# A language-model tower on one Trainium2 core: the gate of the experts rebuilt, and the pole products moved to VectorE

## The chip, the cores and the metric

The kernel runs on one core of one Trainium2 chip. The metric is the device time of one execution in microseconds (us), the median of the runs that are shown. The engines are named as in the profile: PE (TensorE; PEld is its weight load), DVE (VectorE), ACT (ScalarE), POOL (GpSimd), SP (SyncE, which here only issues DMAs). The profile gives each stretch the TensorE clock that was granted, 1.00 for 2.4 GHz and 0.50 for 1.2 GHz.

## The reference

The input is 4 x 2048 token ids; the stream is h, 4 x 2048 x 64, float32. Five phases follow one another:

1. Embedding: rows of three tables, small projections with gelu, a layer norm.
2. Four state-space layers. In each: layer norm, a convolution of the 64 channels with a kernel K made of 64 complex poles a channel (`K = 2*real(einsum(Cd, exp(dtA*arange(L))))`), gelu, a mixing `z = Wout @ y + bout`, and `h = h + z1*sigmoid(z2)`.
3. Mixture of 8 experts: `w = softmax(mean over batch of x @ Wr + br)`, two layers with batch norm and relu for each expert, `y = sum_e w_e * (h_e @ Wo_e + bo_e)`. Here x is the layer norm of h.
4. Attention with a sigmoid, 8 heads. 5. A routed MLP over the upper half of the tokens.

## The kernel before, in words

Every phase is a block of five hand-written programs, one for each engine, that meet through semaphores; a block ends when all five have ended. The order of the instructions in a program is fixed by hand, and an instruction that waits holds everything behind it on its engine. The tokens stand as 64 tiles of 128 (`TILES`), a tile's tokens on the 128 partitions.

**State-space layers** (`state_space_layers`). A layer has three stages.
- States: 32 pairs of channels in 4 groups. For a group PE makes the states (`into_state`, L1201), DVE turns, scans and turns them back (`states`, L1042 to L1068, nine kinds of operation), PE convolves within a chunk (`within`, L1215) and adds what the states bring (`out_of_state`, L1225), and ACT applies gelu (L921). PE's `out_of_state(g)` waits for DVE's `states(g)`, and DVE's `states(g)` for PE's `into_state` of the same group.
- Mixing: 8 blocks of 8 tiles. PE turns y and multiplies by Wout, ACT takes the sigmoid (L935), DVE multiplies (L1139), adds to the stream `hs` (L1143) and, except in the last layer, takes the statistics of each tile (`bn_stats`, L1074). In layers 0 and 1 DVE also reduces the turns of the poles two layers on (`fractions`).
- Layer norm, not after the last layer: DVE makes the variance (`spread`, to L1086), ACT takes the root, DVE the reciprocal (L1090) and the shift (L1092); ACT and DVE normalise two quarters of the tiles each. `chunk_turns` stands between the variance and the reciprocal in layers 0 and 1.

The powers of the poles for the next layer are made beside the states: ACT takes sines and cosines in four quarters (`trigonometry`), POOL multiplies up the decays of a quarter (`multiply_up`, a copy and seven small products, L206 and L211) and multiplies sines and cosines by them (`products`, L220, 128x2032 elements). After the fourth quarter DVE makes the factors of the next layer (`pole_factors`, L1007 to L1028), waiting for `powers_ok`.

The stream before the first layer was stored to DRAM (`parked_resid`) since its place in SBUF (`all_resid`) serves as scratch. SP loads the Toeplitz tiles (`toep`, L853) through the layers; after the last group it brings the parked stream back into `u` (L855), and DVE adds it to `hs` in one operation (L1163), which ends the block.

**Gate of the experts** (`expert_mixture`, first block). SP issues 43 small loads of weights. DVE takes the layer norm over all tiles at once (L60, L64, L66, L68, L74: five passes over 128x4096), waiting for the loads ahead of the root. PE turns x in eight blocks of four tiles (L1542), ACT copies them out (L1433), PE makes the logits of 16 chunks (L1548, 64 records), DVE the softmax (L1497 on). The weights of the experts are turned (L1560) into one PSUM bank, copied twice (ACT L1440, DVE L1525), spread over partitions by 16 matmuls (L1569) with ACT's copies (L1445) from two banks, and multiplied with the biases (L1576). The second block is the experts themselves.

## Time and profile before

| | us |
|---|---|
| median of 3 runs | 2695.14 (2691.23 to 2699.23) |
| profiled execution, its own time | 2694.35 |
| its span | 2692.6 |
| PE busy | 2334.2 |
| ACT busy | 1415.8 |
| DVE busy | 869.4 |
| POOL busy | 265.7 |

The span runs from the first to the last instruction; 1.75 us of the execution's own time lie around it. Attention takes the stretch from about 905 to 2500 us with PE busy throughout; the change does not touch it. The state-space layers lie from 166.8 to 632.8 us and the gate from 632.8 to 715.8 us. There the engines wait for one another by turns, so shares over the whole span say little, and stretches and timelines are read instead. In a timeline a bracket gives the idle time of the engine before the instruction and what ended it.

### The profile page before, as it was taken

The numbers are of one execution on the slowest core, as the hardware profiler recorded it, in microseconds if no ns is written. First come the engines' busy times: TensorE is split into PE (matmuls) and PEld (weight loads), VectorE is DVE, ScalarE is ACT, GpSimd is POOL, SyncE is SP. The second block draws the span as 40 slices with busy tenths as digits, with TensorE's granted clock in tenths as the row PEclk, the third lists the DMA queues.
The fourth block names the chain that finished last, engine by engine and source line by source line (L and its number), as shares of the span: only waits on it lengthen the run. The fifth ranks groups of instructions, "written<-read, shape, count | busy, mean of one in ns | idle before, by whom it ended". The sixth has DMA issues, their size and how long they took to land. (4 is left out here: it accounts for less than half of the span.)

```text
span 2692.6 us, 39537 instructions
## 1 busy us (share of the span) xinstructions
PE 2334.2 (87%) x16583; PEld 1031.6 (38%) x16583; DVE 869.4 (32%) x1498; ACT 1415.8 (53%) x1823; POOL 265.7 (10%) x233
## 2 busy tenths in 40 slices
PE   4647595864796999999999999999999999999676
PEld 3447484763323333333333333333333333333232
DVE  7777989787257000100000100000100000000355
ACT  7643636333344555555555555555555555555332
POOL 7516263200000000000000000000000000000020
PEclk9765777776697999999999999999999999999888
DMA  4320111111000000000000000000000000000001
GB/s 65 32 71 25 41 45 37 33 40 50 1 1 14 1 1 1 1 1 1 1 1 1 1 1 1 1 1 1 1 1 1 1 1 1 1 1 1 5 0 31
DMA packets 57586, 34.50 MB, mean 13 GB/s; under 512 B 21022, under 2 KB 55558, under 8 KB 57158
## 3 DMA queue, kind: packets, MB, share of 16 engines
q1 hardware_dynamic: 54342, 27.05, 3.6%
q0 software_dynamic: 3072, 4.98, 1.8%
q8 instruction: 129, 2.11, 0.3%
q14 instruction: 43, 0.35, 0.0%
HBM read 27.56 MB, written 4.46 MB: 12 GB/s over the span
## 5 line engine op out<-in xcount | busy, mean ns | idle before, releaser
L1950 ACT ACTIVATE sigmoid_attention_sig<-sigmoid_attention_ps_s 128x1024 f32<-128x1024 f32 x1024 | 965.5, 1029 | 692.8 <-PE sigmoid_attention_ps_s L1900 692.8
L1913 PE MATMUL sigmoid_attention_acc<-sigmoid_attention_sig,sigmoid_attention_v 128*64 128x512 f32 x4096 | 928.6, 595 | 0.0
L1913 PEld LDWEIGHTS sigmoid_attention_acc<-sigmoid_attention_sig,sigmoid_attention_v 128*64 128x64 f32 x4096 | 278.3, 137 | 515.7 <-issue 421.7
L1900 PE MATMUL sigmoid_attention_ps_s<-sigmoid_attention_y_hi,sigmoid_attention_x_hi 64*128 64x512 f16 x2048 | 391.6, 379 | 0.7 <-DVE sigmoid_attention_v L1982 0.7
L1900 PE MATMUL sigmoid_attention_ps_s<-sigmoid_attention_y_lo,sigmoid_attention_x_hi 64*128 64x512 f16 x2048 | 388.5, 376 | 0.0
L1900 PE MATMUL sigmoid_attention_ps_s<-sigmoid_attention_y_hi,sigmoid_attention_x_lo 64*128 64x512 f16 x2048 | 388.5, 376 | 0.0
L1959 DVE TENSOR_SCALAR sigmoid_attention_y_hi<-sigmoid_attention_ps_p 128x512 f16<-128x512 f32 x64 | 44.2, 691 | 829.2 <-PE sigmoid_attention_ps_p L1856 829.2
L1900 PEld LDWEIGHTS sigmoid_attention_ps_s<-sigmoid_attention_y_hi,sigmoid_attention_x_hi 64*128 64x128 f16 x2048 | 99.1, 93 | 350.3 <-issue 206.9
L1966 DVE TENSOR_SCALAR sigmoid_attention_v<-sigmoid_attention_ps_p 128x512 f32<-128x512 f32 x48 | 33.2, 691 | 494.3 <-PE sigmoid_attention_ps_p L1873 494.3
L2062 POOL MEMSET routed_mlp_w<- 128x512 f32 x1 | 0.5, 524 | 1897.0 <-POOLq L1839 1897.0
L1900 PEld LDWEIGHTS sigmoid_attention_ps_s<-sigmoid_attention_y_hi,sigmoid_attention_x_lo 64*128 64x128 f16 x2048 | 99.8, 94 | 121.1
L1900 PEld LDWEIGHTS sigmoid_attention_ps_s<-sigmoid_attention_y_lo,sigmoid_attention_x_hi 64*128 64x128 f16 x2048 | 100.7, 95 | 60.6
L1201 PE MATMUL state_space_layers_ps_s<-streams_u,tate_space_layers_turned 128*64 128x64 f32 x1024 | 44.0, 262 | 73.8 <-DVE streams_u L1105 71.3
L1225 PE MATMUL state_space_layers_ps_y<-ate_space_layers_carried,poles_powers 64*128 64x64 f32 x1024 | 85.0, 341 | 23.4 <-DVE ate_space_layers_carried L1068 23.4
L1225 PEld LDWEIGHTS state_space_layers_ps_y<-ate_space_layers_carried,poles_powers 64*128 64x128 f32 x1024 | 82.3, 252 | 25.9 <-DVE ate_space_layers_carried L1068 25.2
L921 ACT ACTIVATE streams_y<-state_space_layers_ps_y 128x512 f32<-128x512 f32 x32 | 31.2, 1078 | 107.8 <-PE state_space_layers_ps_y L1225 107.7
L1186 PE MATMUL state_space_layers_ps_j<-all_ident,poles_powers 128*128 128x128 f32 x256 | 42.5, 310 | 52.1 <-PEq L452 49.6
L1215 PE MATMUL state_space_layers_ps_y<-streams_u,state_space_layers_toep 128*128 128x64 f32 x512 | 80.1, 331 | 3.3 <-DMA state_space_layers_toep<-kernel_rows 3.1
L1659 ACT ACTIVATE expert_mixture_h<-expert_mixture_ps,expert_mixture_fold 128x512 f32<-128x512 f32 x64 | 46.4, 774 | 63.4 <-PE expert_mixture_ps L1609 63.4
L1215 PEld LDWEIGHTS state_space_layers_ps_y<-streams_u,state_space_layers_toep 128*128 128x128 f32 x512 | 77.9, 244 | 4.7 <-DMA state_space_layers_toep<-kernel_rows 3.3
L493 POOL DMA_INDIRECT embed_tokens_rows<-in_rows,embed_tokens_index x64 | 75.1, 1173 | 20.8 <-issue 19.2
L211 POOL TENSOR_TENSOR state_space_layers_decay<-state_space_layers_decay 128x8 f32<-128x8 f32 (+6 forms) x84 | 75.6, 900 | 12.0
(424 smaller groups left out, 2339.6 us busy)
## 6 DMA issues: line engine op xcount, KB each, us to landing
state_space_layers_toep<-kernel_rows SPq DMA_DIRECT2D x32, 512.0 KB, 4.2
parked_resid<-all_resid SPq DMA_DIRECT2D x1, 2048.0 KB, 7.2
streams_u<-parked_resid SPq DMA_DIRECT2D x1, 2048.0 KB, 7.8
out_h<-end_turned SPq DMA_DIRECT2D x8, 256.0 KB, 3.2
embed_tokens_rows<-in_rows,embed_tokens_index POOLq DMA_INDIRECT x64, 4.1
streams_w_in<-in_L_attn_Wout SPq DMA_DIRECT2D x8, 32.0 KB, 3.0
streams_b_left<-in_L_attn_bout SPq DMA_DIRECT2D x1, 256.0 KB, 4.9
kernel_rows<-state_space_layers_krow SPq DMA_DIRECT2D x16, 7.9 KB, 1.4
```

The lines of the kernel that those rows point to most:

```text
L211: on.tensor_tensor(out[:, :, done + 1:done + 1 + more], out[:, :, 1:1 + more], over_last(out[:, :, done], more), ALU.mult)
L493: nc.gpsimd.indirect_dma_start(out=rows[:, t % (RING * GROUP), :], out_offset=None, in_=A["rows"], in_offset=bass.IndirectOffsetOnAxis(ap= ...
L1186: last = nc.tensor.transpose(dst[:, q, :], powers[:, l % 2, h * HP + q, ri, :], ident[:, :])
L1201: last = nc.tensor.matmul(ps_s[h % 2][par * D:(par + 1) * D, q, ri, :], turned[:, h % SLOTS, ri, q, par * D:(par + 1) * D], u[:, 2 * (h * ...
L1215: last = nc.tensor.matmul(ps_y[g % 2][i % 2][:, half * HP + i // 2, :], toep[:, n % TOEPS, i, :], u[:, 2 * h * HP + i, :], start=half == 0 ...
L1225: last = nc.tensor.matmul(ps_y[g % 2][par][:, q, :], powers[side, l % 2, g * GP + q, ri, :], carried[side, g % 2, q, ri, :], start=False, ...
L1659: last = nc.scalar.activation(h1[:, s % 2, a, :], ps1[s % 2][:, a, :], ACT.Relu, bias=fold[:, 2 * a, 1, q:q + 1], scale=fold[:, 2 * a, 0, ...
L1900: last = nc.tensor.matmul(ps_s[u % SLOTS][:, h, :], xs[rows, t * P:(t + 1) * P], ys[rows, n % 2, :], start=part == 0, stop=part == 2)
L1913: last = nc.tensor.matmul(acc[h * D:(h + 1) * D, :], v[:, b % 2, j, 2 * hp + h, :], sig[:, u % RING, h, :], start=j == 0 and hp == 0, stop ...
L1950: nc.scalar.activation(sig[:, u % RING, :, :], ps_s[u % SLOTS][:, :, :], ACT.Sigmoid, scale=SCALE / (X_UP * Y_UP)).then_inc(sig_ok, 1)
L1959: nc.vector.tensor_scalar(y_hi[:, n % 2, :], ps_p[:, :], Y_UP / (X_UP * M_UP), None, ALU.mult)
L1966: nc.vector.tensor_scalar(v[:, t // CHUNKS % 2, t % CHUNKS, :, :].rearrange("p h f -> p (h f)"), ps_p[:, :], 1.0 / (X_UP * M_UP), None, AL ...
```

## The change

- Products (`products`, L220) go from POOL to DVE, between the groups of `states`: in layers 1 and 2 the first stands ahead of group 0, then one each ahead of groups 1 and 2, and the last after group 3; in layer 0 they stand ahead of groups 2 and 3 (one each), and two after group 3. POOL keeps `multiply_up`; for each quarter it waits until the product of the one before has read the decays (`powers_ok`), and DVE waits for the decays (`decay_ok`).
- `chunk_turns` of layers 0 and 1 goes ahead of the mixing.
- Last layer: SP brings the parked stream back behind the fourth Toeplitz load, into the half of `powers` that layer 3 does not use (`ew.back`); DVE adds `hs` to it into `resid` ahead of the mixing; the mixing adds its blocks to `resid`, takes the statistics (eight `bn_stats` a block), and makes scale and shift (`ew.rows`). Turned y and gates of that layer stand in the Toeplitz buffer.
- SP loads the experts' weights (43 loads) at the end of the state-space block.
- Gate: x is normalised in eight groups of eight tiles, ordered so that both halves of a chunk come together; DVE takes six groups with two operations each, ACT two with eight small ones each. The logits of four chunks are made as soon as their groups are turned. The turned weights have two PSUM banks and the spread ones four, with the copies shared by ACT (even) and DVE (odd). The folding of the second batch norm into the weights goes behind the softmax, and the sum of the biases behind that.

```diff
-    def products(self, e, on, l, i, decay):
-        e.wait_ge(self.trig_ok, l * self.QUARTERS + i + 1)
+    def products(self, dve, l, i, decay):
+        nc = self.nc
+        dve.wait_ge(self.trig_ok, l * self.QUARTERS + i + 1)
+        if l:
+            dve.wait_ge(self.decay_ok, (l - 1) * self.QUARTERS + i + 1)
         here = self.powers[:, l % 2, self.part(i), :, 1:]
         size = decay[:, :, 1:].unsqueeze(2).broadcast_to([P, self.PER, 2, P - 1])
-        on.tensor_tensor(here, here, size, ALU.mult).then_inc(self.powers_ok, 1)
+        nc.vector.tensor_tensor(here, here, size, ALU.mult).then_inc(self.powers_ok, 1)
...
+class ExpertWeights:
+        store = pw.powers[:, 0].rearrange("p q r k -> p (q r k)")
+        at = [0]
+        def take(n):
+            at[0] += n
+            return store[:, at[0] - n:at[0]]
+        self.back = take(TILES * D)
...
+        sp.wait_ge(self.zeroed, 1)
+        for k in range(3):
+            sp.dma_start(self.bo[32 * k:32 * k + E, :], ffn["bo"]).then_inc(self.loaded, 16)
+        sp.wait_ge(self.loaded, self.COUNT)
...
@@ state_space_layers: sync @@
-            sp.wait_ge(S["y_mm"], LAYERS * GROUPS)
-            sp.dma_start(u[:, :, :].rearrange("p d t -> p (d t)"), dram_resid.rearrange("p t d -> p (t d)")).then_inc(S["back"], 16)
-            sp.wait_ge(S["back"], 16)
+                    if in_last(l) and h == TOEPS:
+                        sp.wait_ge(S["y_mm"], l * GROUPS)
+                        sp.dma_start(ew.back, dram_resid.rearrange("p t d -> p (t d)")).then_inc(ew.returned, 16)
+            ew.load(sp, A)
...
@@ gpsimd @@
             for l in range(LAYERS - 1):
                 for i in range(pw.QUARTERS):
+                    if l or i:
+                        pool.wait_ge(pw.powers_ok, (l + 1) * pw.QUARTERS + i)
                     pw.multiply_up(pool, nc.gpsimd, l + 1, pw.part(i), decay[:, :, :])
-                    pw.products(pool, nc.gpsimd, l + 1, i, decay[:, :, :])
-                    pool.drain()
+                    pool.nop().then_inc(pw.decay_ok, 1)
                 if l + 2 < LAYERS:
                     pool.wait_ge(S["y_mm"], (l + 1) * GROUPS)
                     for i in range(pw.QUARTERS):
                         pw.turns_aside(pool, l + 2, i)
+            pool.wait_ge(S["y_mm"], (LAYERS - 1) * GROUPS)
+            nc.gpsimd.memset(ew.bo, 0.0).then_inc(ew.zeroed, 1)
...
@@ vector @@
             for l in range(LAYERS):
+                following = l + 1 < LAYERS
+                if l and following:
+                    pw.products(dve, l + 1, 0, decay[:, :, :])
                 states(l, 0)
                 if l == 0:
                     pw.chunk_turns(dve, 1)
...
                     split_bias()
                     dve.drain()
                     dve.nop().then_inc(S["bias_ok"], 1)
+                elif following:
+                    pw.products(dve, l + 1, 1, decay[:, :, :])
                 states(l, 1)
+                if following:
+                    pw.products(dve, l + 1, 2 if l else 0, decay[:, :, :])
                 states(l, 2)
+                if l == 0:
+                    pw.products(dve, l + 1, 1, decay[:, :, :])
                 states(l, 3)
-                if l + 1 < LAYERS:
+                if l == 0:
+                    pw.products(dve, l + 1, 2, decay[:, :, :])
+                if following:
+                    pw.products(dve, l + 1, 3, decay[:, :, :])
                     pole_factors(l + 1, flat[:, 2 * N:3 * N])
+                if l + 2 < LAYERS:
+                    pw.chunk_turns(dve, l + 2)
+                if not following:
+                    dve.wait_ge(ew.returned, 16)
+                    nc.vector.tensor_tensor(flat, ew.back, hs[:, :, :].rearrange("p t d -> p (t d)"), ALU.add)
+                    dve.drain()
                 for k in range(BLOCKS):
                     dve.wait_ge(S["gate_ok"], l * BLOCKS + k + 1)
                     for a in range(2):
-                        here = gate[:, k % 2, :, a, :]
+                        here = gates[in_last(l)][:, k % 2, :, a, :]
                         last = nc.vector.tensor_tensor(here, z_bank(k, a)[:, :, 0:D], here, ALU.mult)
                     last.then_inc(S["z_read"], 1)
                     dve.drain()
                     t = slice(BT * k, BT * (k + 1))
-                    nc.vector.tensor_tensor(hs[:, t, :].rearrange("p t d -> p (t d)"), hs[:, t, :].rearrange("p t d -> p (t d)"),
-                                            gate[:, k % 2].rearrange("p j a d -> p (j a d)"), ALU.add).then_inc(S["added"], 1)
+                    stream = hs if following else resid
+                    nc.vector.tensor_tensor(stream[:, t, :].rearrange("p t d -> p (t d)"), stream[:, t, :].rearrange("p t d -> p (t d)"),
+                                            gates[in_last(l)][:, k % 2].rearrange("p j a d -> p (j a d)"), ALU.add).then_inc(S["added"], 1)
                     dve.drain()
-                    if l + 1 == LAYERS:
-                        continue
-                    statistics(hs, BT * k, BT)
+                    statistics(stream, BT * k, BT)
                     if l + 2 < LAYERS:
                         if 1 <= k <= pw.QUARTERS:
                             pw.fractions(dve, l + 2, k - 1)
-                if l + 1 < LAYERS:
-                    spread()
-                    if l + 2 < LAYERS:
-                        pw.chunk_turns(dve, l + 2)
-                    scales(l)
+                spread()
+                scales(l)
+                if following:
                     for mine in (0, 2):
...
@@ expert_mixture, gate @@
+        ORDER = [k + h * NB // 2 for k in range(NB // 2) for h in range(HB)]
+        ASIDE = (1, 5)
...
@@ scalar @@
+                act.wait_ge(ew.loaded, ew.COUNT)
+                act.wait_ge(S["eps_ok"], 1)
+                nc.scalar.activation(sd2, sd2, ACT.Sqrt, bias=bn_eps[:, :])
+                act.wait_ge(S["vec_tr"], 1)
+                nc.scalar.activation(vec[:, :, :], ps_v.rearrange("p (v q) -> p v q", q=PAIRS), ACT.Copy).then_inc(S["vec_ok"], 1)
+                for i in range(3):
+                    nc.scalar.activation(sd[:, i, :], stage("v", i), ACT.Sqrt, bias=bn_eps[:, :])
+                act.drain()
+                act.nop().then_inc(S["sd_ok"], 1)
+                def normalise(k):
+                    for t in range(4 * k, 4 * k + 4):
+                        for a in range(2):
+                            last = nc.scalar.activation(x[:, t, a, :], r_t[:, t, a, :], ACT.Identity, scale=scale_t[:, t, a:a + 1], bias=shift_t[:, t, a:a + 1])
+                    last.then_inc(S["x_aside"], 1)
+                normalise(ORDER[ASIDE[0]])
+                for i, k in enumerate(ORDER):
+                    if i == 1:
+                        normalise(ORDER[ASIDE[1]])
+                    act.wait_ge(S["xt_mm"], i + 1)
+                    nc.scalar.activation(xT[:, k * BLK:(k + 1) * BLK], ps_x[i % 2][:, :], ACT.Copy).then_inc(S["xt_sb"], 1)
...
+                    nc.scalar.activation(wT16[:, k * BLK:(k + 1) * BLK], ps_t[k % 2][:, :], ACT.Copy).then_inc(S["wt_16"], 1)
+                for n in range(0, 4 * PAIRS, 2):
+                    k, q = divmod(n, PAIRS)
+                    act.wait_ge(S["wb_mm"], n + 1)
+                    nc.scalar.activation(wb[:, q, k * BLK:(k + 1) * BLK], ps_b[n % 4][:, :], ACT.Copy).then_inc(S["wb_even"], 1)
...
@@ vector @@
+                for i, k in enumerate(ORDER):
+                    if i in ASIDE:
+                        continue
+                    nc.vector.tensor_tensor(x[:, unit(k), :, :], r_t[:, unit(k), :, :], over_last(scale_t[:, unit(k), :], D), ALU.mult)
                     dve.drain()
+                    nc.vector.tensor_tensor(x[:, unit(k), :, :], x[:, unit(k), :, :], over_last(shift_t[:, unit(k), :], D), ALU.add).then_inc(S["x_own"], 1)
...
                 dve.nop().then_inc(S["soft_ok"], 1)
+                nc.vector.reciprocal(sd2, sd2)
                 for k in range(4):
+                    dve.wait_ge(S["wt_16"], k + 1)
+                    nc.vector.tensor_copy(wT[:, k * BLK:(k + 1) * BLK], ps_t[k % 2][:, :]).then_inc(S["wt_sb"], 1)
+                for n in range(1, 4 * PAIRS, 2):
+                    k, q = divmod(n, PAIRS)
+                    dve.wait_ge(S["wb_mm"], n + 1)
+                    nc.vector.tensor_copy(wb[:, q, k * BLK:(k + 1) * BLK], ps_b[n % 4][:, :]).then_inc(S["wb_odd"], 1)
+                for j in range(2):
+                    nc.vector.tensor_tensor(g2[j], g2[j], sd2[:, j], ALU.mult)
+                dve.drain()
+                for j in range(2):
+                    nc.vector.tensor_tensor(w2[j], w2[j], g2[j], ALU.mult)
+                dve.wait_ge(S["bias_mm"], 1)
+                nc.vector.tensor_tensor(bo, bo, ps_y[0:ROWS, 0, :], ALU.add).then_inc(S["bo_ok"], 1)
...
@@ tensor @@
+                own = aside = 0
+                for i, k in enumerate(ORDER):
+                    if i in ASIDE:
+                        aside += 1
+                        pe.wait_ge(S["x_aside"], aside)
+                    else:
+                        own += 1
+                        pe.wait_ge(S["x_own"], own)
+                    if i >= 2:
+                        pe.wait_ge(S["xt_sb"], i - 1)
+                        last = nc.tensor.transpose(ps_x[i % 2][:, j * P:(j + 1) * P], x[:, 4 * k + j, :, :].rearrange("p a d -> p (a d)"), ident[:, :])
+                    if i == 3:
+                        pe.wait_ge(S["vec_ok"], 1)
+                    if i >= 3 and i % 2:
+                        logits = (i - 3) // 2
+                        pe.wait_ge(S["xt_sb"], i - 1)
+                        for c in range(4 * logits, 4 * logits + 4):
+                            for h in range(HB):
+                                a = h * SEQ + c * P
+                                nc.tensor.matmul(ps_l[:, c, :], xT[:, a:a + P], wr, start=h == 0, stop=h == HB - 1)
+                for c in range(CHUNKS - 4, CHUNKS):
+                    for h in range(HB):
+                        a = h * SEQ + c * P
+                        last = nc.tensor.matmul(ps_l[:, c, :], xT[:, a:a + P], wr, start=h == 0, stop=h == HB - 1)
...
+                    if k >= 2:
+                        pe.wait_ge(S["wt_sb"], k - 1)
+                        last = nc.tensor.transpose(ps_t[k % 2][:, j * P:(j + 1) * P], parts[:, 4 * k + j, :], ident[:, :])
+                for n in range(4 * PAIRS):
+                    k, q = divmod(n, PAIRS)
+                    if q == 0:
+                        pe.wait_ge(S["wt_16"], k + 1)
+                    if n >= 4:
+                        if n % 2:
+                            pe.wait_ge(S["wb_odd"], (n - 4) // 2 + 1)
+                        else:
+                            pe.wait_ge(S["wb_even"], (n - 4) // 2 + 1)
+                    nc.tensor.matmul(ps_b[n % 4][:, :], sel16[:, q, :], wT16[:, k * BLK:(k + 1) * BLK], start=True, stop=True).then_inc(S["wb_mm"], 1)
+                pe.wait_ge(S["wt_sb"], 4)
```

## Rows read from the trace of the kernel before

**Rows 1.** States, layers 0 (end), 1, 3: us, busy PE PEld DVE ACT POOL, PEclk.
```profile
222.40:261.30 38.90, 38.79 (x320) 38.01 (x320) 30.69 (x40) 3.94 (x4) 18.95 (x13) 0.50 0.05 15
321.00:383.10 62.10, 57.53 (x673) 55.41 (x673) 55.23 (x62) 24.53 (x29) 42.07 (x28) 0.72 0.15 44
555.40:605.40 50.00, 47.01 (x673) 45.22 (x673) 38.46 (x44) 13.73 (x18) 0.00 (x0) 0.88 0.19 54
```

**Rows 2.** The pole products of layer 0 on VectorE (ns min/median/max).
```profile
L220 DVE TENSOR_TENSOR poles_powers<-poles_powers,streams_u x4: 2272/2273/2276, 56.0 to 62.6; 128x2032 f32<-128x2032 f32 x4
```

**Rows 3.** Timeline (start us, us, engine), VectorE beside GpSimd, layers 0 and 2.
```profile
201.43 4.59 DVE L1110 CAST tate_space_layers_b_part<-streams_b_left 128x512 bf16<-128x512 f32 x1
...
471.47 4.49 POOL L220 TENSOR_TENSOR poles_powers<-poles_powers,state_space_layers_decay 128x2032 f32<-128x2032 f32 x1
471.55 0.68 DVE L1043 TENSOR_TENSOR all_resid<-state_space_layers_ps_s,state_space_layers_g_im 128x512 f32<-128x512 f32 x1
472.33 4.19 DVE L1045 TENSOR_TENSOR all_resid<-all_resid 128x512 f32<-128x512 f32 x1
...
476.72 8.38 POOL L211 TENSOR_TENSOR state_space_layers_decay<-state_space_layers_decay 128x8 f32<-128x8 f32 x7
```

**Rows 4.** Timeline, `out_of_state` of layers 0, 1 (groups 2, 3) and 2 (group 3).
```profile
222.48 7.09 PE L1225 MATMUL state_space_layers_ps_y<-ate_space_layers_carried,poles_powers 64*128 64x64 f32 x64 [9.30 <-DVE ate_space_layers_carried L1068]
...
362.44 5.06 PE L1225 MATMUL state_space_layers_ps_y<-ate_space_layers_carried,poles_powers 64*128 64x64 f32 x64 [1.11 <-DVE ate_space_layers_carried L1068]
...
375.97 7.09 PE L1225 MATMUL state_space_layers_ps_y<-ate_space_layers_carried,poles_powers 64*128 64x64 f32 x64 [1.45 <-DVE ate_space_layers_carried L1068]
...
497.01 6.37 PE L1225 MATMUL state_space_layers_ps_y<-ate_space_layers_carried,poles_powers 64*128 64x64 f32 x64 [2.42 <-DVE ate_space_layers_carried L1068]
```

**Rows 5.** Timeline, VectorE from the variance to the scales, layers 1 and 2.
```profile
420.68 0.23 DVE L1086 SCALAR_TENSOR_TENSOR state_space_layers_stat<-state_space_layers_stat 128x64 f32<-128x64 f32 x1
...
423.83 0.55 DVE L1090 RECIPROCAL state_space_layers_stat<-state_space_layers_stat 128x64 f32<-128x64 f32 x1
...
537.09 0.55 DVE L1090 RECIPROCAL state_space_layers_stat<-state_space_layers_stat 128x64 f32<-128x64 f32 x1 [0.42 <-ACT state_space_layers_stat L902]
```

**Rows 6.** Timeline, the mixing: two blocks of layer 2, first of layer 3.
```profile
530.01 0.73 DVE L1139 TENSOR_TENSOR all_resid<-state_space_layers_ps_y,all_resid 128x256 f32<-128x256 f32 x2
...
532.65 0.74 DVE L1139 TENSOR_TENSOR all_resid<-state_space_layers_ps_y,all_resid 128x256 f32<-128x256 f32 x2
...
612.19 0.76 DVE L1139 TENSOR_TENSOR all_resid<-state_space_layers_ps_y,all_resid 128x256 f32<-128x256 f32 x2 [13.95 <-ACT all_resid L935]
```

**Rows 7.** Timeline, the gate of the experts from its start to the first expert.
```profile
632.87 4.42 DVE L60 TENSOR_REDUCE gate_stat<-all_resid 128x64 f32<-128x4096 f32 x1 [0.32 <-PEq L838]
...
669.06 11.24 PE L1548 MATMUL gate_ps_l<-expert_mixture_wr,expert_mixture_xT 128*128 128x8 f32 x64 [0.69 <-ACT expert_mixture_xT L1433]
...
681.86 0.28 DVE L1497 SCALAR_TENSOR_TENSOR gate_lg<-gate_ps_l,expert_mixture_br 128x128 f32<-128x128 f32 x1
...
686.53 1.09 PE L1560 MATMUL gate_ps_t<-all_ident,gate_parts 128*96 128x128 f32 x4 [4.85 <-DVEq L1520]
...
715.78 3.79 PE L1609 MATMUL expert_mixture_ps<-expert_mixture_xT,expert_mixture_w 64*128 64x512 f32 x8 [1.05 <-PEq L1372]
```

**Rows 8.** Groups by line: busy us, mean ns; durations used for the gate.
```profile
L1433 ACT ACTIVATE expert_mixture_xT<-gate_ps_x 128x512 f32<-128x512 f32 x8 | 4.5, 597 | 7.5 <-PE gate_ps_x L1542 7.5
L1569 PE MATMUL gate_ps_b<-gate_wT,gate_sel 96*128 96x512 bf16 x16 | 8.7, 611 | 3.0 <-ACT expert_mixture_wb L1445 1.5 <-DVE gate_wT L1525 1.5
L1486 DVE RECIPROCAL expert_mixture_sd<-expert_mixture_sd 128x512 f32<-128x512 f32 x1 | 3.4, 3353 | 0.1
```

**Rows 9.** Timeline: one engine's small tiles, and the last weight loads issued.
```profile
537.98 10.71 ACT L907 ACTIVATE streams_y<-streams_hs,state_space_layers_stat 128x64 f32<-128x64 f32 x32 [0.92 <-DVE state_space_layers_stat L1092]
...
652.41 1.18 SPq L1406 DMA_DIRECT2D expert_mixture_bo<-in_L_ffn_bo  x3
```

**Rows 10.** DMA issues: KB, us to landing.
```profile
parked_resid<-all_resid SPq DMA_DIRECT2D x1, 2048.0 KB, 7.2
```

254 lines of the change are left out of this document (104 added, 150 removed).

## The prediction

> **What bounds the kernel now.** I read the slices of the span first: outside attention, where PE is busy throughout and nothing changes, no engine is full, so the waits decide. Then I read the stretches of the state stages [rows 1], then the timeline inside them [rows 3, 4], and last the timeline from the end of the layers to the first expert [rows 5 to 7].
>
> In the state stages DVE and PE take turns. DVE is busy 55.2 of 62.1 us in layer 1, but 38.5 of 50.0 in layer 3, which has the same groups and no work on POOL [rows 1]. The difference is in single operations: while POOL has a product of 4.49 us under way, DVE's L1045, two inputs in SBUF, lasts 4.19 us, and it ends about when the product does; L1043, one input in PSUM, lasts 0.68 in the same moment [rows 3]. In layer 0 a cast, one of three alike of which the others last 0.43, takes 4.59 [rows 3]. So each of POOL's 12 products can cost DVE up to 4 us. PE follows DVE: in layer 0 it waited 9.3 us for group 1 [rows 4], and the whole second half then ran at a granted clock of 0.50, the lower level of 1.2 GHz, with PE busy 38.8 of 38.9 us [rows 1]. In layer 1 it waits only 1.11 and 1.45 us for groups 2 and 3 [rows 4].
>
> The gate is one chain: 632.9 to 681.9 us up to the logits' first reader, to 686.5 for the softmax, to 715.8 for the spread weights and the biases' sum [rows 7]. Nothing of it lies beside other work.
>
> **Products on DVE, layers 1 and 2.** Removed: the blocking. Added on DVE: one product of 2.27 us [rows 2] ahead of groups 0, 1 and 2, and one after group 3, which with `pole_factors` and `chunk_turns` fits between the last `out_of_state` and the first gate, in layer 3 6.8 us (605.4 to 612.2 [rows 1, 6]). Layer 3's 50.0 us and three products are 56.8: if DVE alone set the pace, layer 1 would gain 5.3 of its 62.1 us. But what it can gain at PE's clock of now is what PE waits for DVE: once group 0 is past, 1.11 and 1.45 us, 2.5 in all [rows 4]; the rest is PE's own chain, `within(1)` and its neighbours at the lower clock. DVE does come that early: a group without blocking takes about 10 us (50.0 less some 3 for PE's first states and 7 for its last `out_of_state`, over four), with a product 12.3, against a mean of 13 now ((62.1 - 3 - 7)/4). In layer 2 PE waits 2.42 us ahead of group 3 [rows 4] and DVE's gain is again 0.7 a group with the same start: 3.1 us. Bounds for each: 0, if the first product's wait for its sines eats it, and 5.3.
>
> Waits added: DVE's product waits for sines (ACT) and for decays (POOL), and behind it stands a group of `states`, for which PE waits. POOL waits for the product before, with the next `multiply_up` behind; that takes 8.4 us beside a busy DVE [rows 3], with its copy and gaps about 9.1, and DVE wants the product 10 us after the one before. It just fits. The last product of layer 0 follows its neighbour directly, so DVE stands about 5 us there, in cover.
>
> **Layer 0.** The cast loses 4.2 us [rows 3], and group 1 of that layer loses a blocking of the same size: it ends at about 213.9 instead of 222.4, and PE's chain of `out_of_state`, `within` and states, all at 0.50, begins there [rows 4]. The two products on DVE (ahead of groups 2 and 3) are hidden behind this chain of 38.9 us. PE paces it, so the gain carries through. If the clock rose to 1.00 after the first two parts (14 us at 7.09 each), the rest of 25 us would halve until DVE paced: about 17 us in all. From the other side only the cast's 4.2. I take 8.5. Against this, POOL's turns of layer 2 now start while DVE is in `pole_factors`, and DVE may reach the mixing 3 us late, which it half makes up: -1.5. Net 7.0.
>
> **`chunk_turns`.** In layers 0 and 1 it stands between variance and reciprocal: 420.9 to 423.8, 2.9 us; without it, in layer 2, DVE waits 0.42 for the root [rows 5]. Gain 2.5 us in layer 1, and 2.2 in layer 0 (the same operations without a gap of 0.3): 4.7; ahead of the mixing it lies in the same 7 us of cover (in layer 0 it helps to make DVE late, counted above).
>
> **End of layer 3.** The stream's return (2 MB, 7.2 us on the way out [rows 10]) is moved ahead of four Toeplitz loads on SP's queue. They have at least 10 us each to their reader: 0. If they were late: +8. The 43 weight loads issue in 20.8 us (632.8 to 653.6 [rows 9]) behind the last Toeplitz load, so they end about 606; their first reader is at 636: 0. DVE's addition over 128x4096 (4.4 us, as L60 [rows 7]) goes from the end to the 14 us in which DVE waits for the first gate [rows 6]. In exchange the mixing slows from about 2.1 us a block (632.9 - 4.7 - 612.2, over 7.6) to 2.64, the interval that layer 2 shows with statistics [rows 6]: 612.2 + 7 x 2.64 is 630.7 for the last block, and 5.1 us on (532.65 to 537.09 and two small operations) the scales are ready [rows 5, 6]. With the block's end the gate starts at 636.3 instead of 632.8: 3.5 lost.
>
> **Gate, to the logits.** Gone: five passes of 4.4 us, the wait for loads, the root. From the new start: ACT folds the variances (1.7 us), normalises its first group in 8 operations of 0.335 (10.71/32 [rows 9]) to 4.4, copies (0.60 each [rows 8]) to 5.0, and normalises its second to 7.7. DVE's six groups are ready from 1.5 to 8.8 us. PE turns groups 0 to 2 behind ACT, group 3 at 8.3. From there PE paces: five groups at 0.85 and four batches of logits. These are 11.24 us for all 64 records [rows 7], about 12 if wholly at 0.50 and 7.2 at 1.00. Sum 8.3 + 4.3 + 11.2: 23.8, less than 1 of it hidden; I take 23. Now this point is 47.4 after the start, so 24.4 gained; bounds 18 to 29, by the clock.
>
> **Gate, the rest.** DVE no longer waits for the 8 bias products: 1.5 gained. Softmax unchanged, 4.6. The tail now takes 29.3 us [rows 7]. New: DVE's reciprocal of 3.35 us [rows 8] comes first and holds its first copy, for which PE's third turn waits, so the turns end 6.4 us after the softmax instead of 10.2. The 16 spreads are 8.7 us of PE [rows 8], now without gaps: 15.1. But DVE's last odd copy, four small products and the biases' sum hold the last matmuls, which overlapped before: from 17.5 on, 9 us as now. Sum 26.5: 2.8 gained; bounds 0 and 6.
>
> **Sum.** Layers 7.0 + 2.5 + 3.1, `chunk_turns` 4.7, gate 24.4 + 1.5 + 2.8 - 3.5 = 25.2: 42.5 us. From the profiled execution's own 2694.35, which lies 0.8 below the median: 2652. Embedding, experts, attention and MLP have the same instructions: 0.
>
> **A rule against the trace.** The rows say that a POOL product holds DVE's operations with two inputs in SBUF, and a cast, entirely and PSUM-reading ones not at all [rows 3]. The Trainium skill (GPSIMD Engine Reference, Key points) says the same of the shared interface: contention with instructions that have two SBUF inputs. It therefore speaks against this change as well, since the product is such an instruction on DVE and `multiply_up` goes on beside it; that is rival 3 below. Its table of elementwise cost (3.1) puts 2293 against 4497 ns for 2048 elements; by it twelve products are 27.5 us of DVE, by [rows 2] 27.3.
>
> **Rivals.** 1, *PE's clock recovers*: with shorter gaps PE stays at 1.00 in the layers. For it: layer 3, granted 0.88, without POOL's work [rows 1]. Against: each product is itself a new gap of 2.3 us for PE, and layer 0 stayed at 0.50 through 39 busy us [rows 1]. Layers 15.5 + 5.3 + 5.3, the rest as in the sum (4.7 + 25.2), and 2 more from logits at the higher level: 58, 2636. Chance 0.22.
> 2, *PE paces the layers, the blocking was free*: nothing from the products, only `chunk_turns` and a gate at its lower bound of 23: 2694.35 - 28, 2666. For it: PE busy 57.5 of 62.1 us in layer 1 [rows 1]. Against: 9.3 us of waiting in layer 0 [rows 4]. Chance 0.17.
> 3, *the chain of decays becomes the bound*, the slower side: POOL's `multiply_up`, 8.4 us beside DVE [rows 3], is held further by products and denser groups. Past 10 us a quarter each of nine chained quarters makes DVE wait: 9 x (X - 10). It takes away the gain at X = 14.7 and makes the kernel slower by over 0.3% from 15.6; at 16, 2706. Against: DVE was as dense in the 8.4 us measured. Chance 0.03.
> 4, *the early return starves the Toeplitz loads and the gate waits for its weights*, so that all lies within 0.3% of before (8 us): chance 0.01.
>
> **How the numbers follow.** The forecast has 0.57: 2652, its own range 2644 to 2660. The range for 8 in 10 takes in half of rival 1 and nearly all of 2: 2635 to 2667. Faster by over 0.3% (8 us, about what a measurement tells here): 0.57 + 0.22 + 0.17 = 0.96; same 0.01; slower 0.03.
>
> **What would show it.** L220 twelve more times on DVE at 2.3 us, and L1045 at 0.7 throughout; layer 0's last `out_of_state` ending 8 us earlier; layer 1's states in 59.5 us; nothing between L1086 and L1090; the gate's start at 619 (636.3 less 17.3 for layers and `chunk_turns`), its logits 23 us on, and 54 us for all of it. Wrong: DVE idle for POOL or ACT ahead of L220, a state stage over 62 us, PE waiting for `toep` in layer 3, or logits later than 30 us.

## The result and the profile after

The changed kernel takes 2676.91 us in the median of 4 runs against 2697.18 before; the ratio is 0.9927, interval 0.9906 to 0.9949. Forecast were 2652 us and a range of 2635 to 2667: faster it is, by 20 us and not by 42.5. Over all executions of the two kernels that were made for this study it is 25 us: 2697.2 (median of 99) against 2672.2 (of 19).

The profiled execution of the changed kernel is the slowest of its four (2685.7, span 2684.0), so I took four more profiles of it and three of the kernel before, and compare stage by stage. The states of a layer end with PE's last `out_of_state`, every other stage where the next one begins; all in us, means over the profiles:

| stage | before (4) | after (5) | difference | forecast |
|---|---|---|---|---|
| embedding | 169.5 | 175.4 | +5.9 | 0 |
| states, layer 0, with what leads to them | 92.0 | 80.4 | -11.6 | -8.5 |
| mixing and norm, layer 0 | 59.0 | 69.0 | +10.0 | -0.7 |
| states, layer 1 | 61.9 | 61.9 | 0 | -2.5 |
| mixing and norm, layer 1 | 59.9 | 61.5 | +1.6 | -2.5 |
| states, layer 2 | 63.5 | 60.7 | -2.8 | -3.1 |
| mixing and norm, layer 2 | 51.8 | 50.7 | -1.1 | 0 |
| layer 3 | 77.2 | 80.6 | +3.4 | +3.5 |
| gate | 83.3 | 55.2 | -28.1 | -28.7 |
| the rest | 1977.3 | 1978.2 | +0.9 | 0 |

Outside the embedding the profiles say 2526.0 against 2498.3, a gain of 27.7. The four of before lie from 2519.7 to 2531.8 there and the five of the changed kernel from 2495.0 to 2502.1, so this gain is clear of the spread, and a difference of 1 or 2 us in one stage is not. The gate and layer 3 came as forecast, the layers before did not, and the embedding is 6 us longer in these profiles with the same instructions.

Stretches of the changed kernel (us, busy PE, PEld, DVE, ACT, POOL, PEclk): layer 0's second half of the states, its mixing and norm, layer 1's states, and the gate up to the logits. The first and third answer to [rows 1].

```profile
228.90:262.40 33.50, 31.51 (x320) 30.80 (x320) 27.89 (x25) 7.89 (x8) 9.99 (x24) 0.65 0.06 17
262.40:331.40 69.00, 31.53 (x340) 23.98 (x338) 64.14 (x139) 36.87 (x79) 14.70 (x13) 0.75 0.09 24
331.40:393.50 62.10, 57.73 (x673) 55.90 (x673) 52.02 (x60) 24.33 (x29) 11.35 (x24) 0.72 0.15 44
649.80:675.95 26.15, 21.19 (x98) 20.25 (x99) 11.72 (x35) 13.14 (x31) 4.99 (x7) 0.50 0.00 1
```

Layer 0 now recovers from 0.50 to 0.65 and VectorE waits less; then VectorE is busy 64.1 of 69.0 us in the mixing. Layer 1's states last what they lasted at the same clock of 0.72, although POOL's products no longer block VectorE: L1124, which is L1045 of before, lasts 0.69 us in each of the four groups. POOL's small multiplications still hold it a little; beside them L1125 lasts 1.11 instead of 0.68 us and the scan L1132 2.98 instead of 2.29. VectorE's timeline over the end of layer 0's states shows why the mixing comes late:

```profile
256.36 2.28 DVE L224 TENSOR_TENSOR poles_powers<-poles_powers,state_space_layers_decay 128x2032 f32<-128x2032 f32 x1 [0.16 <-issue]
263.10 2.27 DVE L224 TENSOR_TENSOR poles_powers<-poles_powers,state_space_layers_decay 128x2032 f32<-128x2032 f32 x1 [4.46 <-POOLq L213]
265.41 1.77 DVE L1086 COPY state_space_layers_cdz<-poles_cols 64x32 f32<-64x32 f32 x1
...
282.36 0.42 DVE L1237 TENSOR_TENSOR all_resid<-state_space_layers_ps_y,all_resid 128x256 f32<-128x256 f32 x1
```

```profile
263.12 9.57 POOL L145 TENSOR_TENSOR poles_powers<-poles_kk,poles_cols 128x1024 f32<-128x1024 f32 x4 [0.17 <-issue]
```

Two products with a wait of 4.46 us for the decays between them, and then a copy of 64x32 that lasts 1.77 us where it takes 0.2 in layer 1 (four in 0.80). Here the four take 7.33 us: POOL's four turns (L145) lie beside them. VectorE reaches the first block at 282.4, 19.9 us after PE's last `out_of_state`; before it was 7.6. In layer 1, which the forecast left out, the same turns meet the end of `pole_factors`:

```profile
393.28 0.68 DVE L1101 TENSOR_TENSOR state_space_layers_g_im<-state_space_layers_cdw,poles_cosine 128x512 f32<-128x512 f32 x1
393.88 2.38 DVE L1102 TENSOR_TENSOR all_resid<-state_space_layers_cdw,poles_sine 128x512 f32<-128x512 f32 x1
396.19 2.38 DVE L1103 TENSOR_TENSOR all_resid<-state_space_layers_cdw,poles_sine 128x512 f32<-128x512 f32 x1
398.49 2.10 DVE L1104 COPY state_space_layers_rho<-poles_rho 128x480 f32<-128x480 f32 x1
...
406.36 0.41 DVE L1237 TENSOR_TENSOR all_resid<-state_space_layers_ps_y,all_resid 128x256 f32<-128x256 f32 x1
```

PE's waits for VectorE, against [rows 4]: 4.97 us in layer 0 (9.30 before), and in layer 1 a wait of 2.33 for group 0 (1.68 before), behind the first product, which in turn waited 1.73 us for ScalarE:

```profile
228.93 0.48 PE L1318 MATMUL state_space_layers_ps_y<-ate_space_layers_carried,poles_powers 64*128 64x64 f32 x2 [4.97 <-DVE ate_space_layers_carried L1147]
...
346.33 0.48 PE L1318 MATMUL state_space_layers_ps_y<-ate_space_layers_carried,poles_powers 64*128 64x64 f32 x2 [2.33 <-DVE ate_space_layers_carried L1147]
```

The gate starts at 649.8; 15.1 of it is the embedding, so it is 634.7 against the 619 of the forecast. PE in it, against [rows 7]:

```profile
651.33 1.11 PE L1606 MATMUL gate_ps_x<-all_ident,gate_x 128*128 128x128 f32 x4 [1.20 <-DVE gate_x L1520]
654.47 1.97 PE L1606 MATMUL gate_ps_x<-all_ident,gate_x 128*128 128x128 f32 x8 [2.02 <-ACT gate_x L1492]
658.17 1.08 PE L1606 MATMUL gate_ps_x<-all_ident,gate_x 128*128 128x128 f32 x4 [1.74 <-ACT expert_mixture_xT L1500]
659.05 3.42 PE L1616 MATMUL gate_ps_lv<-poles_powers,expert_mixture_xT 128*128 128x8 f32 x16
...
680.98 0.45 PE L1633 MATMUL gate_ps_t<-all_ident,gate_parts 128*96 128x128 f32 x1 [3.70 <-DVEq L1569]
...
705.46 1.22 PE L1686 MATMUL expert_mixture_ps<-expert_mixture_xT,poles_powers 64*128 64x512 f32 x2 [1.05 <-PEq L1461]
```

### The profile page after: what moved, and what is told of

Read it like the earlier page. It is cut to its first block and busy times, and to the rows that moved or that the text cites. A ratio compares the mean times of both kernels' runs of the same rounds, so it can differ in the third digit from the quotient of the medians.

```text
span 2684.0 us, 39649 instructions
## 1 busy us (share of the span) xinstructions
PE 2356.1 (88%) x16583; PEld 1049.2 (39%) x16583; DVE 886.1 (33%) x1588; ACT 1418.9 (53%) x1835; POOL 183.1 (7%) x222
## 3 DMA queue, kind: packets, MB, share of 16 engines
HBM read 27.56 MB, written 4.46 MB: 12 GB/s over the span
## 5 line engine op out<-in xcount | busy, mean ns | idle before, releaser
L1318 PE MATMUL state_space_layers_ps_y<-ate_space_layers_carried,poles_powers 64*128 64x64 f32 x1024 | 78.6, 323 | 16.8 <-DVE ate_space_layers_carried L1147 16.8
L1318 PEld LDWEIGHTS state_space_layers_ps_y<-ate_space_layers_carried,poles_powers 64*128 64x128 f32 x1024 | 76.0, 235 | 18.9 <-DVE ate_space_layers_carried L1147 17.9
L1294 PEld LDWEIGHTS state_space_layers_ps_s<-streams_u,tate_space_layers_turned 128*64 128x64 f32 x1024 | 41.2, 174 | 71.5 <-DVE streams_u L1185 69.1
```

Source lines behind the costliest of these rows:

```text
L1294: last = nc.tensor.matmul(ps_s[h % 2][par * D:(par + 1) * D, q, ri, :], turned[:, h % SLOTS, ri, q, par * D:(par + 1) * D], u[:, 2 * (h * ...
L1318: last = nc.tensor.matmul(ps_y[g % 2][par][:, q, :], powers[side, l % 2, g * GP + q, ri, :], carried[side, g % 2, q, ri, :], start=False, ...
```

## The experiments

"Outside the embedding" is the profile's span less the start of the layers; the median of whole executions stands beside it.

**The changed kernel again.** No edit.

> The changed kernel once more, unchanged. Its profiled execution reached the first matmul of the layers at 181.9 us, against 166.8 before, with the granted clock at 0.50 from 40 to 60 us. Theory A (the embedding's clock differs from execution to execution, whatever the kernel): this execution begins its layers at another time, somewhere from 166 to 182, and the rest of it takes the same time as in the first to within 2 us. Theory B (the change itself lengthens the embedding, for example by where its code or tiles lie): again 180 to 184.

The layers begin at 178.7, not at 166.8, and not in 180 to 184; outside the embedding 2495.0 (2502.1 in the first), the difference all in the states and mixings of layers 1 and 2. In layer 1's states PE's granted clock was 0.78, and 0.72 in the first; they took 60.9 us. Median 2673.66, ratio 0.9924 (0.9896 to 0.9952). Undecided between the theories.

**Products back on POOL.**

```diff
                     pw.multiply_up(pool, nc.gpsimd, l + 1, pw.part(i), decay[:, :, :])
-                    pool.nop().then_inc(pw.decay_ok, 1)
+                    pw.products(pool, nc.gpsimd, l + 1, i, decay[:, :, :])
+                    pool.drain()
...
```

> The changed kernel with the 12 products back on POOL, in the places they had before; chunk_turns stays ahead of the mixing, the gate stays new. Theory A (the products' move brings 14 us in layer 0's states and loses them again in the two mixings, where VectorE arrives 12 and 6 us later): layers up to the gate's start take 465.5 us (465.95 of before, less 4.7 for chunk_turns, plus 4.3 for the statistics in the last mixing) against 467.9 in the changed kernel, so this kernel is 2 us faster or the same. Theory B (the move is worth the predicted 12.6 us, and the missing time is the embedding's clock): 12 us slower than the changed kernel. From theory A also: VectorE reaches the first block of layer 0's mixing within 8 us after the last out_of_state, not 20.

Median 2663.41, ratio 0.9897 (0.9863 to 0.9930), outside the embedding 2488.8: not 12 us slower than the changed kernel but 9.5 faster. Its stages: states of layer 0 79.0, here and below from the first `into_state` on, so without what leads to them (82.9 in the first profile of before, 79.0 to 79.2 in the other three, 69.0 in the changed kernel); mixing and norm 57.0, then 61.9 and 57.4.

```profile
180.90:259.90 79.00, 59.75 (x674) 57.28 (x673) 72.26 (x86) 31.85 (x38) 38.28 (x28) 0.69 0.19 55
259.90:316.90 57.00, 29.17 (x338) 22.03 (x338) 53.47 (x119) 36.62 (x79) 12.46 (x12) 0.74 0.11 29
316.90:378.80 61.90, 54.41 (x673) 52.59 (x673) 54.76 (x63) 24.40 (x29) 42.02 (x28) 0.78 0.15 44
```

With POOL at 42 us and blocking VectorE, layer 1's states take 61.9 us, as without it (62.1): there the blocking costs no time (point 3 of the next section looks at why). Moving the products trades 79.0 + 57.0 us for 69.0 + 69.0 in layer 0 and costs 4 us in layer 1's mixing: 6 of the 9.5 us. Of the others some 5 lie in layer 3, in the gate and behind it and 1.6 go back in layer 2, which no run assigns to the products; the gate alone takes 53.3 to 55.7 us in the profiles of the changed kernel. As a whole the product move, in the order that the changed kernel gives it, is a loss; `chunk_turns` alone gives layers 0 and 1 their 2 to 2.5 us each (59.0 to 57.0, 59.9 to 57.4), as forecast. That VectorE would reach layer 0's mixing within 8 us held too: 7.0.

**POOL's turns after `pole_factors`.**

```diff
                     pool.wait_ge(S["y_mm"], (l + 1) * GROUPS)
+                    pool.wait_ge(S["rho_ok"], l + 2)
```

> The changed kernel, but POOL's turns of the poles (turns_aside) also wait until VectorE has made the pole factors. Theory A (POOL's turns hold VectorE's copies and products in pole_factors): pole_factors falls from 14.3 us in layer 0 and 12.9 in layer 1 to 7.5 each, VectorE reaches the mixing 6 us earlier in layer 0 and 5 in layer 1; the turns now lie beside the first two blocks and give back 2 each: 7 us faster than the changed kernel. Theory B (the lateness is the last product and its wait of 4.46 us for the decays, the turns only fill the time): pole_factors shortens by under 2 us, within 2 us of the changed kernel.

VectorE's timeline of layer 0 there:

```profile
255.86 0.80 DVE L1087 COPY state_space_layers_cdz<-poles_cols 64x32 f32<-64x32 f32 x4
...
261.28 0.68 DVE L1108 TENSOR_TENSOR state_space_layers_g_im<-state_space_layers_g_im,all_resid 128x512 f32<-128x512 f32 x1
262.10 0.18 DVE L161 TENSOR_SCALAR poles_spin<-poles_cols 128x32 f32<-128x32 f32 x1
262.35 1.72 DVE L163 TENSOR_SCALAR poles_spin<-poles_spin 128x32 f32<-128x32 f32 x1
264.15 1.79 DVE L165 TENSOR_TENSOR poles_spin<-poles_spin 128x32 f32<-128x32 f32 x1
266.01 2.28 DVE L167 TENSOR_TENSOR poles_sine<-poles_spin,poles_kk 128x512 f32<-128x512 f32 x1
```

`pole_factors` falls to 6.1 us (14.2 in the changed kernel), so it was the turns; but these now hold `chunk_turns` (9.0 us instead of 2.7). Layer 0's mixing 67.2 instead of 69.0, outside the embedding 2497.0, median 2669.47 (ratio 0.9903, 0.9879 to 0.9927): the mechanism of A, the gain of B. Blocking that is moved is not removed.

**PE busy up to the gate.**

```diff
+                for i in range(48):
+                    nc.tensor.transpose(ps_j[0][:, i % HP, :], ident[:, :], ident[:, :])
...
```

> The changed kernel with 48 more transposes of the identity at the end of PE's program for the layers, read by nobody: they fill the 8.3 us that PE idles ahead of the gate. Theory A (the gate's logits and turns run at the lower clock because PE fell idle before them): the granted clock in the gate up to the logits rises from 0.50, the four batches of logits take 1.9 us instead of 3.4 each and the turns half as long, 8 us gained up to the softmax, 8 in all. Theory B (PE's many short waits inside the gate keep the clock at 0.50 whatever came before): no change up to the softmax, total within 2 us of the changed kernel.

The stretch of the filler, and the gate up to the logits:

```profile
629.00:637.00 8.00, 5.73 (x55) 5.37 (x52) 6.99 (x32) 2.50 (x5) 0.00 (x0) 1.00 0.00 0
637.00:663.50 26.50, 20.80 (x97) 19.93 (x97) 11.99 (x36) 13.14 (x31) 5.03 (x7) 0.54 0.00 1
```

PE comes to the gate at 1.00 and falls to 0.50 inside it; the batches stay at 3.42 us, 26.2 up to the logits. The result is that of theory B, but its reason is not shown: the 48 transposes took 5.46 us, and PE still idled 2.93 us ahead of the gate (8.33 before), so this idleness is not told apart from the waits inside. Median 2674.30, ratio 0.9938 (0.9913 to 0.9962).

**All groups of the gate on VectorE.**

```diff
-        ASIDE = (1, 5)
+        ASIDE = ()
...
```

> The changed kernel with all eight groups of the gate normalised on VectorE; ScalarE only copies. In the changed kernel PE waits 1.2, 2.0 and 1.7 us for VectorE, for ScalarE's group and for its copy before its fourth turn, starts the logits 9.2 us after the gate's start, and then is busy 16.8 us at a granted clock of 0.50. Theory A (those waits cost what they last): logits' first batch starts 2.4 us earlier, up to the softmax 23.8 us instead of 26.2, in all 2 us faster. Theory B (the waits also lower the clock): the four batches take under 3 us each instead of 3.4, up to the softmax 20 us or less, 6 us faster or more.

```profile
653.02 1.12 PE L1603 MATMUL gate_ps_x<-all_ident,gate_x 128*128 128x128 f32 x4 [0.25 <-DVE gate_x L1517]
655.14 1.12 PE L1603 MATMUL gate_ps_x<-all_ident,gate_x 128*128 128x128 f32 x4 [1.00 <-DVE gate_x L1517]
656.97 1.11 PE L1603 MATMUL gate_ps_x<-all_ident,gate_x 128*128 128x128 f32 x4 [0.71 <-DVE gate_x L1517]
657.88 3.42 PE L1613 MATMUL gate_ps_lv<-poles_powers,expert_mixture_xT 128*128 128x8 f32 x16
```

The waits add up to 3.2 us instead of 5.0 (1.20, 0.25, 1.00 and 0.71), the logits start 1.5 us earlier (24.7 up to their reader instead of 26.2), the batches stay at 3.42. Theory A, two thirds of its size; median 2673.56, ratio 0.9893 (0.9857 to 0.9929). ScalarE's share of the groups is no gain.

**PE busy in the norms.** The same filler, 96 transposes after each mixing of layers 0 to 2, and 48 ahead of the gate.

> The changed kernel with 96 transposes of the identity, read by nobody, at the end of each mixing of layers 0 to 2, in the 22 us in which PE idles through the layer norm, and 48 ahead of the gate. Theory A (the states of layers 1 and 2 run at a mean granted clock of 0.72 and 0.75 because PE comes to them from idleness): the clock of these stages rises over 0.85, each takes 57 us or less instead of 61 to 62, 10 us faster in all. Theory B (the clock in the states is set by what PE does in them): the stages keep 61 to 62 us, within 3 us of the changed kernel; their first groups may be a little shorter.

States of layers 1 and 2 take 58.6 us each at 0.76, between the theories. Unfilled profiles of the changed kernel have 58.7 and 58.9 for layer 2 too, but 60.8 to 62.2 for layer 1, and the mended kernel with fillers below has 61.6 and 61.0. The fillers also ended too early: ahead of layer 1's states they took 10.70 us, and PE then idled 12.27 us, so what a PE without idleness would do was not tried. Median 2671.36 (ratio 0.9905, 0.9876 to 0.9934). I take it for no effect that these runs can show.

**Products on VectorE, mended.** In layers 1 and 2 the last product ahead of group 3; in layer 0 `split_bias` (VectorE's split of the layers' biases into bf16 parts) between the last two; turns behind `chunk_turns`.

```diff
+                    pool.wait_ge(pw.chunk_in, l + 3)
...
-                if l == 0:
-                    pw.products(dve, l + 1, 1, decay[:, :, :])
+                if following:
+                    pw.products(dve, l + 1, 3 if l else 1, decay[:, :, :])
                 states(l, 3)
...
```

> The changed kernel with products still on VectorE, but with what they hold up moved: in layers 1 and 2 the last product stands ahead of group 3, where VectorE waits 3.7 to 4.2 us for PE; in layer 0 split_bias stands between the last two products, in the 4.46 us that VectorE waits for the decays; and POOL's turns wait until chunk_turns is through. Theory A (late mixing is the whole debt of the products): mixing and norm of layers 0 and 1 fall from 68.8 and 61.5 us to 59 and 58, layer 0's states by 3: 13 us faster than the changed kernel, near 2660. Theory B (VectorE's own new 2.27 us per product is what costs): mixings shorter by 4 each at the most, the states longer, 5 us faster at best.

```profile
201.30:266.30 65.00, 55.19 (x674) 52.79 (x673) 59.21 (x69) 31.57 (x38) 10.15 (x22) 0.75 0.23 66
266.30:332.00 65.70, 31.05 (x336) 23.16 (x336) 59.65 (x140) 36.66 (x79) 16.27 (x14) 0.73 0.09 26
332.00:393.90 61.90, 57.67 (x673) 55.84 (x673) 54.20 (x64) 24.34 (x29) 11.36 (x24) 0.72 0.16 44
```

Layer 1's mixing falls from 61.5 to 58.5 as theory A has it; layer 0's stays at 65.7 instead of 59: VectorE still reaches it 13.3 us after the last `out_of_state` (19.9 in the changed kernel), of which it waits 1.96 for the decays. Outside the embedding 2488.1, 10 us less than the changed kernel; median 2666.67, ratio 0.9881 (0.9842 to 0.9920).

**Products on VectorE in layer 0 only.** As above, with layers 1 and 2 on POOL.

> As the run before it, but only layer 0's products on VectorE; in layers 1 and 2 they are on POOL, in the places of before. Theory A (in layers 1 and 2 PE paces the states, so VectorE's blocking is free there): states of layers 1 and 2 take 61 to 62 us as with the products on VectorE, mixing 57.5, total within 2 us of the run before it and 4 to 8 us below the kernel with all products on POOL (2663), since layer 0's states fall from 79 to 66. Theory B (the blocking costs there too): states of layers 1 and 2 longer by 3 us each than in the run before it.

States 64.5, 62.0 and 61.4 in layers 0, 1 and 2 (run before: 65.0, 61.9, 61.1), mixings 66.1 and 58.2; outside the embedding 2490.2. Theory A: in layers 1 and 2 it makes no difference which engine has the products. The median, 2672.01 (ratio 0.9903, 0.9871 to 0.9934), lies 5 us above the run before it, and not 4 to 8 below the kernel with all products on POOL, as theory A had it. Against that kernel layer 0 gains 14.5 us in the states (79.0 to 64.5) and loses 9.1 in its mixing (57.0 to 66.1) and 1.6 ahead of the states; the other stages together are 5.1 us longer, 2.5 of them behind the gate, and no run says why.

**More profiles of both kernels, and a filler in the embedding of both.** The filler:

```diff
+            for i in range(96):
+                nc.tensor.transpose(ps_f[1][:, 0:P // D, :].rearrange("p k d -> p (k d)"), ident[:, :], ident[:, :])
```

> The kernel before once more, for a second profile. Theory A (chance in the embedding): the layers begin at another time than 166.8 us, anywhere from 165 to 190, and the span without the embedding, 2525.8 us in the first profile, comes again within 4 us. Theory B (the changed kernel has a longer embedding, by its place in memory or its code): 165 to 168 again.

> The kernel before with 96 transposes of the identity, read by nobody, in the 15 us in which PE waits for ScalarE at 28 to 43 us of the embedding. Theory A (the clock falls to 0.50 there in most executions, and that PE-bound phase is then up to 20 us longer): the clock stays at 1.00 through the gap, the layers begin at 168 plus or minus 3, and the times of its executions lie within 8 us of one another, the median at or a little under the kernel before's 2696. Theory B (the fall has another cause): the layers begin anywhere from 166 to 190 as without the filler, the same spread of 15 to 20 us.

> The changed kernel with the same filler in the embedding. Theory A: layers begin at 168 plus or minus 3, spread under 8 us, median 2668; the difference to the kernel before with the filler is then what the change does outside the embedding, 24 to 30 us. Theory B: median and spread as without the filler (2675, 18 us).

> The kernel before, third profile. Outside the embedding two of its profiles take 2525.8 and 2531.8 us, and the changed kernel 2502.1 and 2495.0; so by the profiles the change is worth 30 us, by the medians 21. Theory A (the embedding's length is drawn by chance from the same spread for both kernels, 165 to 190, and the medians' 9 us are luck): this one lies anywhere in it. Theory B (the changed kernel has the longer embedding, by 6 to 9 us on the average): 165 to 173 here again, as in both profiles so far.

> The changed kernel, third profile. Theory A: embedding anywhere from 165 to 190. Theory B: 170 to 182, above the kernel before's, as in its two profiles so far (181.9 and 178.7). Both: 2495 to 2502 us outside it.

> The kernel before, fourth profile, same expectations as for its third: theory A anywhere from 165 to 190, theory B 165 to 173.

> The changed kernel, fourth profile, same expectations as for its third: theory A anywhere from 165 to 190, theory B 170 to 182.

Start of the layers: before 166.8, 173.3, 167.4, 170.3; changed 181.9, 178.7, 167.4, 170.3, and 178.7 in a fifth. The third pair and the fourth are equal: a longer embedding as a property of the changed kernel (theory B) is refuted by its 167.4. Whether the averages differ at all (169.5 against 175.4) these few can't say. The second profile of before takes 2531.8 us outside the embedding and the fourth 2519.7, both 6 us from the first (2525.8) and outside the 4 us of theory A; most of the difference lies in layer 2's states for the second (66.3 us) and in layer 0's for the fourth. The kernel before again has medians of 2697.02, 2698.15 and 2696.83, the changed one 2668.59 and 2669.35 beside the last two (two executions each). The filler did not do what its theory A said: the layers began at 178.7 (before) and 173.5 (changed), the executions of before still spread over 16 us (2690.29 to 2706.25, median 2697.34), those of the changed kernel over 3 (2667.88 to 2670.91, 4 of them, median 2669.29). In the profile of before with the filler the granted clock reads 1.00 from 32 to 42 us and 0.50 from 43 to 62; the 96 transposes had taken 10.74 us of the gap, and PE idled 4.60 more before its next matmul. So this filler was too short to try theory A. What differs between the profiles is PE's clock, seen in the rate of its matmuls. The same instruction of the embedding, in the kernel with products mended (layers from 189.8), in the kernel before again (173.3) and in the changed kernel's third profile (167.4):

```profile
57.80 1.11 PE L521 MATMUL embed_tokens_ps_h<-embed_tokens_featT,embed_tokens_w_ig 64*64 64x512 f32 x1
```

```profile
57.90 1.11 PE L517 MATMUL embed_tokens_ps_h<-embed_tokens_featT,embed_tokens_w_ig 64*64 64x512 f32 x1
```

```profile
57.19 0.64 PE L521 MATMUL embed_tokens_ps_h<-embed_tokens_featT,embed_tokens_w_ig 64*64 64x512 f32 x1
```

A group of the embedding takes 7.1 us at 1.11 and 3.8 at 0.64. After 49 us the 189.8 profile has ten groups at the slow rate, the 181.9 seven, the 173.3 four, the 166.8 and the changed kernel's 167.4 one or less. When the rate changes differs from execution to execution.

**Mended and filled.** The mended kernel, `ASIDE = ()`, and the fillers in embedding and norms.

> The mended kernel (products on VectorE, last product ahead of group 3, split_bias between products, turns behind chunk_turns) with all gate groups on VectorE, the filler in the embedding and 96 filling transposes in each layer norm. Theory A (the clock falls through PE's idleness and costs what the profiles show): 168 for the embedding, and the rest 2488 less 1.5 for the gate less 5 for the states' clock: 2481, so 2651. Theory B (fillers don't help, clock returns only under the work's own conditions): 2666 as the mended kernel.

Outside the embedding 2488.2, median 2661.11, ratio 0.9877 (0.9860 to 0.9894): the lowest median here, 5 us better than theory B and 10 short of A. It beats the kernel before beside it by 34 us and the changed one by 11 (2672.2 over all its executions). The fillers have no part in it outside the embedding, where the mended kernel without them had 2488.1; what is left, 5.6 us in the median, lies in the embedding (layers from 170.7), where four executions can't tell the filler from chance.

**Products on POOL, mended, with the changed kernel beside it.** `split_bias` behind group 3, turns behind `chunk_turns`, `ASIDE = ()`.

> The new gate with all 12 products on POOL (the best of the kernels so far, 2488.8 us outside the embedding), and its three debts moved: layer 0's split_bias stands after group 3 of the states and no longer ahead of group 1, POOL's turns wait until chunk_turns is through, and VectorE normalises all groups of the gate. Theory A (in layer 0 VectorE's work ahead of group 1 sets the pace, elsewhere PE does): layer 0's states fall from 79.0 to 71.5, its mixing stays within 2 us of 57, the gate falls by 1.5: 2480 to 2483 outside the embedding, 2655 in the median. Theory B (POOL's blocking moves along with the groups and eats it): layer 0's states 76 or more, 2487, 2662.

> The changed kernel beside it on the same chip. Outside the embedding 2495 to 2502 us as in its four profiles, median of its executions 2669 to 2676; theory A of the run beside it then makes that one 15 to 17 us faster, theory B 8 to 10.

```profile
182.00:251.20 69.20, 57.93 (x674) 55.54 (x673) 63.09 (x63) 31.67 (x39) 42.46 (x28) 0.74 0.22 62
251.20:315.30 64.10, 29.86 (x338) 22.14 (x338) 59.57 (x142) 36.57 (x79) 13.59 (x12) 0.74 0.10 26
```

The states fall to 69.2, even below the 71.5 of theory A: without a product moved, only by `split_bias`, group 1 is ready 9.6 us earlier (PE waits 3.96 us for it instead of 9.29). The mixing rises from 57.0 to 64.1, which A did not have: `split_bias` takes 9.0 us behind group 3, one cast of it 4.56 beside POOL's last product, and VectorE reaches the mixing 11.1 us after the last `out_of_state` instead of 7.0; POOL's turns, now beside the first two blocks, hold an addition in each (1.83 and 2.21 us instead of 0.69). Outside the embedding 2488.8, as with unmended products on POOL; median 2664.64 (ratio 0.9877, 0.9863 to 0.9892) against 2673.92 of the changed kernel beside it (2501.8 outside the embedding). Theory A held in the states, B in the sum. All versions together point to the bound of layer 0: from its first states to layer 1's, VectorE is busy 124.2 of 138.0 us in the changed kernel, 125.7 of 136.0 with products on POOL, 118.9 of 130.7 mended, 122.7 of 133.3 here. With both mended, products on VectorE are worth 2.6 us in layer 0 (130.7 against 133.3, one profile each). I read from this that earlier states only make VectorE's queue of work stand in the mixing; no run takes work off VectorE to prove it.

## Why the prediction was wrong

Outside the embedding 27.7 of the 42.5 us came. Of the 14.8 that are missing, layer 0 has 7.6 and layer 1 6.6.

1. **Gate** (-24.4, -1.5, -2.8): measured -28.1 together, right within 1 us, by two misses of opposite sign. Up to the logits 26.2 instead of 23 from the gate's start. The forecast took 11.2 us for the batches and about 12 for a clock of 0.50, but the 11.24 us of before had a granted clock of 0.63, and wholly at 0.50 the four batches took 13.8. The tail took 22.1 to 24.5 instead of 26.5, which made up for it. Layer 3's mixing cost 3.4 (3.5). The early stream, the 43 loads and the addition of 128x4096 were free: PE waits for no DMA in layer 3 or in the gate, and after the addition VectorE still waits 9.62 us for the first gate.
2. **Layer 0, "DVE may reach the mixing 3 us late, which it half makes up: -1.5"**: this step failed. DVE is 12.3 us late, and mixing and norm take 69.0 us where they take 57.0 with DVE in time (second run). From the end of group 3 (256.2) to where the first gate would be ready (262.4 + 7.6 = 270.0) there are 13.8 us, and into them go a product, the wait and a product (2.3 + 4.5 + 2.3), `pole_factors` (14.2 beside the turns, 6.4 before) and `chunk_turns` (2.8): 26.1. The forecast counted each of these as "in cover", never their sum against the cover. In the profile of before that it read there were 18.5 us for `pole_factors` alone, since PE came to its last part 3.9 us after group 3 was ready; in the other three PE waits 3.0 to 3.1 us for group 3, as it waits 1.96 in the changed kernel, and they have about 14.2. Put back on POOL, with `chunk_turns` in its new place, the products leave VectorE at the mixing after 7.0 us, and it takes 57.0 (second run); with the turns moved from `pole_factors` to `chunk_turns` it is there after 18.2, and it takes 67.2 (third run). So the lateness is the products', and the turns are part of it. Mixing and norm came out at +10.0 instead of -0.7, and ate the 11.6 gained in the states (forecast 8.5, from a profile whose states were the longest of four by 1.9 to 3.8 us; the clock rose to 0.65 on the way, towards the upper bound). That the move of `split_bias` alone brings the same gain in the states (79.0 to 69.2, last pair of runs) the forecast did not consider.
3. **Layers 1 and 2, 2.5 and 3.1**: in layer 1's states nothing. The forecast took PE's waits for groups 2 and 3 as gain. Group 2's went and group 3's fell to 1.1 us, but the first product holds group 0 (2.33 us of PE instead of 1.68), and with the blocking of a POOL product left in place the stage takes the same 61.9. The bound of 0 stood in the text, with part of this reason. That PE paces the stage is not the whole of it either. In the first profile of before PE was busy 57.5 us at a clock of 0.72; in the other three it has more than twice the waits, 8.2 us (0.84, 3.40 and 3.97 in the second), and a higher clock, and the stage takes 61.9 again:

```profile
324.70:386.60 61.90, 53.68 (x673) 52.02 (x673) 55.41 (x61) 24.36 (x29) 42.01 (x28) 0.78 0.15 44
```

```profile
352.20 5.89 PE L1225 MATMUL state_space_layers_ps_y<-ate_space_layers_carried,poles_powers 64*128 64x64 f32 x64 [3.40 <-DVE ate_space_layers_carried L1068]
...
379.49 7.09 PE L1225 MATMUL state_space_layers_ps_y<-ate_space_layers_carried,poles_powers 64*128 64x64 f32 x64 [3.97 <-DVE ate_space_layers_carried L1068]
```

   With products on POOL the stage takes 61.9 to 62.0 us whether the clock is 0.72, 0.75 or 0.78 (eight profiles), so there the clock does not set it; what is left is VectorE with its blocked operations. The changed kernel frees VectorE, but in four of its five profiles PE ran at 0.72 and was busy 57.7 us and more, and only in the fifth, at 0.78, did the stage fall to 60.9:

```profile
328.20:389.10 60.90, 54.16 (x673) 52.33 (x673) 54.29 (x62) 24.43 (x29) 12.15 (x24) 0.78 0.16 45
```

   So what PE no longer waited it spent at the lower clock. Why the clock is lower there is open. Rival 2, PE pacing the layers and the blocking free, gave the right time for this stage with half of the reason. Its 28 us in all are near the 27.7 by luck: it had `chunk_turns` alone for the layers, 4.7, where the 3.9 measured in layers 0 to 2 are 15 us won and 12 lost again. The 2.8 in layer 2 is within what the clock does: with products on POOL it takes 61.9, in the mended kernels 61.0 and 61.1, and the kernel before has 60.1 to 66.3.
4. **`chunk_turns`**, 4.7: right in itself (4.5 with products on POOL), lost in the changed kernel, since ahead of the mixing it lengthens the queue where VectorE is already late. In layer 1 the forecast did not count the turns beside `pole_factors` at all; with them, the last product and `chunk_turns` ahead of the mixing VectorE reaches it after 12.8 us instead of 7.0, and mixing and norm come out at +1.6 instead of -2.5.
5. **Embedding, "the same instructions: 0"**: same instructions don't mean the same time. It added 5.9 us in the mean of the profiles, by chance as far as nine profiles can say; the range of 8 in 10 had no room for it. Without it the measured gain of 27.7 would lie at the very edge of the range (2694.35 less 27.35 is 2667), still 14.8 short of the sum: the failed step is 2.

Rival 1 (the clock recovers) held only in the end of layer 0. Rival 3 (decays) did not occur, and its price was misread: seven small multiplications, 8.4 us in most quarters of before, take 3.9 to 5.3 in the states of the changed kernel. The 4.46 us that VectorE waits ahead of layer 0's last product are that chain, which restarts only when VectorE has read the decays; the forecast had them as 5 us in cover. Of its own signs of being wrong two came, DVE idle for POOL (4.46 us) and ACT (1.73 us) ahead of a product and layer 1's states over 62 us, and both lie in the steps that failed.

On the rule: operations with a single input in SBUF are held by POOL's turns too, L163, 128x32, at 1.72 us where it takes 0.18 (third run), and a COPY of 128x480 at 2.10 against 0.40 (changed kernel, layer 1). The Trainium skill (GPSIMD Engine Reference, Key points) names contention for instructions in a 2-port perf mode or with two SBUF inputs; the forecast told only the second half. Whether the first half covers these, the traces don't say, since they name no mode; but unheld TENSOR_SCALAR takes 0.43 us for 128x512 where TENSOR_TENSOR takes 0.69. That PSUM readers are spared holds; beside the turns of the mended kernel (seventh run), L1243 with both inputs in SBUF takes 1.83 and 2.21 us instead of 0.69, L1238 between them its usual 0.74:

```profile
280.39 1.83 DVE L1243 TENSOR_TENSOR streams_hs<-streams_hs,all_resid 128x512 f32<-128x512 f32 x1
...
283.34 0.74 DVE L1238 TENSOR_TENSOR all_resid<-state_space_layers_ps_y,all_resid 128x256 f32<-128x256 f32 x2
284.17 2.21 DVE L1243 TENSOR_TENSOR streams_hs<-streams_hs,all_resid 128x512 f32<-128x512 f32 x1
```


## What to carry to other kernels

Before an operation moves onto an engine, add up all that the engine has to do until its next deadline, and set it against the cover once: here 26.1 us stood in 13.8, and each part by itself had looked hidden. What an engine waits for another in one profile is not what a stage can gain: here the waits in one stage were 4 us in one profile and 8 in three, and the stage took the same. Blocking by a neighbour costs only where the blocked engine sets the pace; put it back in one stage at a time to see which stages those are. And compare stages of several profiles before a difference of medians is given to the change: this kernel's untouched first phase varies by 23 us.

## What the runs showed of the hardware

- The first phase lasts 166.8 to 189.8 us with the same instructions, by the rate of PE's matmuls: 64x512 takes 1.11 us at a granted clock of 0.50 and 0.64 at 1.00. The clock can only be read where the trace has records of it. In the kernel before again the first record lies at 77.1 us, in the mended kernel at 83.9, and a stretch without records reads 1.00. So 1.00 stands for both of these stretches of that profile, though PE, busy throughout, gets through 57 matmuls in 13 us of the first and 48 in 6 us of the second:

```profile
64.00:77.00 13.00, 13.00 (x57) 9.40 (x56) 4.47 (x21) 5.35 (x10) 10.26 (x10) 1.00 0.56 53
78.00:84.00 6.00, 6.00 (x48) 4.14 (x48) 1.31 (x4) 3.50 (x7) 4.48 (x6) 1.00 1.02 59
```

- PE that came at 1.00 to the gate, after 2.9 us of idleness, ran at a mean of 0.54 in it, with waits of 1.3, 2.0 and 1.7 us ahead of its turns. Unread transposes that leave 3 to 12 us of idleness before a stage did not keep the clock up in it.
- POOL's turns (128x1024, 9.57 us for four) hold one VectorE operation each, however small: the first copy of 64x32, 0.2 us by itself, took 1.77, and all four of them 7.33 instead of 0.80.
- POOL's chain of seven multiplications of 128x8 takes 8.38 us in the kernel before and 3.90 to 4.71 in the changed one (layer 1), where VectorE is busy beside it too, but with other operations; no run isolates which of them matter.
